# Reordering the tensor and vector engines' work in 32 transformer steps: feed-forward products in two places, second attention ahead of the turns

### What is the reference?

```python
xn = layernorm(x)
s = xn
for l in range(2):                               # two layers, 2 heads of 64
    xl = ln(s, ln1)
    q, k, v = xl @ wq + bq, xl @ wk + bk, xl @ wv + bv      # rotary factors on q and k
    s = s + softmax(q k^T / 8) v @ wo            # attention
    hid = ln(s, ln2) @ w1 + b1                   # 128 -> 512
    s = s + (hid * sigmoid(1.702 * hid)) @ w2    # feed-forward, 512 -> 128
# beside it, on xn: 64 routed experts (top 8, capacity 64) and one shared expert
h_shared = silu(xn @ wg) * (xn @ wu) @ wd
x = x + s * silu(routed + h_shared)
```

### What does the change do?

On TensorE the second unit's `hidden_out` is split: its first half (8 products) goes ahead of `attention(0)`, its second half stays behind `project(0)`. `attention(1)` goes ahead of `shared_turn` or `expert_turn`, and `project(1)` ahead of `shared_down` or `expert_down`. On VectorE `residual(0)` goes directly behind `sums(1)`, so ahead of `shared_products` or `expert_products`; `z1_late` goes ahead of `attended(0)`; in late steps `moments(0)` goes ahead of `attended(1)`, and `z2_late(n, 0)` ahead of `residual(1)`.

```diff
--- before.py
+++ after.py
@@ -591,14 +591,14 @@
                                 if f % 2:
                                     last.then_inc(s["hid"], 1)
 
-                        def hidden_out(g):
+                        def hidden_out(g, t):
                             pe.wait_ge(s["hT"], FC * (w + g) + FC)
-                            for t in range(TPU):
-                                for f in range(FC):
-                                    last = pe.matmul(pb[4 + g][:, t * C:(t + 1) * C], hT[:, g, f, t * P:(t + 1) * P],
-                                                     W0[:, lf, 1024 + f * C:1024 + (f + 1) * C],
-                                                     start=(f == 0), stop=(f == FC - 1))
-                            last.then_inc(s["y"], 1)
+                            for f in range(FC):
+                                last = pe.matmul(pb[4 + g][:, t * C:(t + 1) * C], hT[:, g, f, t * P:(t + 1) * P],
+                                                 W0[:, lf, 1024 + f * C:1024 + (f + 1) * C],
+                                                 start=(f == 0), stop=(f == FC - 1))
+                            if t == TPU - 1:
+                                last.then_inc(s["y"], 1)
 
                         def scores(g):
                             pe.wait_ge(s["qk_sb"], u + g + 1)
@@ -670,7 +670,8 @@
                         if att:
                             scores(0)
                         if ffn:
-                            hidden_out(0)
+                            hidden_out(0, 0)
+                            hidden_out(0, 1)
                         if att:
                             scores(1)
                             if early_layer:
@@ -683,29 +684,31 @@
                                 shared_hidden(n, 1)
                             else:
                                 expert_hidden(i)
+                        if ffn:
+                            hidden_out(1, 0)
+                        if att:
                             attention(0)
                             prob_turn(1)
                             project(0)
                         if ffn:
-                            hidden_out(1)
+                            hidden_out(1, 1)
                         if att:
+                            attention(1)
                             if early_layer:
                                 shared_turn(n)
                             else:
-                                pe.wait_ge(s["v_sb"], n + 1)
                                 expert_turn(i)
-                            attention(1)
                             for k, f in enumerate(fronts(n)):
                                 if k:
                                     pe.wait_ge(s["hsT"], n + 1)
                                 turn1(f, k)
+                            project(1)
                             if ffn:
                                 pe.wait_ge(s["xout"], 2 * n - 1)
                             if early_layer:
                                 shared_down(n)
                             else:
                                 expert_down(i)
-                            project(1)
                             for k, f in enumerate(fronts(n)):
                                 if f < HALF:
                                     logits(f, k)
@@ -1170,27 +1173,29 @@
                                 chosen(n, 0)
                             if PICK <= n <= KEYS:
                                 search(n, 2)
+                            for f in fronts(n):
+                                if f >= HALF:
+                                    z1_late(f)
                             attended(0)
                             if n < R_STEPS:
                                 chosen(n, 1)
                             turned(1)
                             sums(1)
+                            residual(0)
                             if early_layer:
                                 shared_products(n)
-                            for f in fronts(n):
-                                if f >= HALF:
-                                    z1_late(f)
-                            if not early_layer:
+                                attended(1)
+                                moments(0)
+                            else:
                                 expert_products(i)
-                            residual(0)
-                            attended(1)
-                            moments(0)
+                                moments(0)
+                                attended(1)
                         if ffn:
                             result(1)
                         if att:
-                            residual(1)
                             if not early_layer:
                                 z2_late(n, 0)
+                            residual(1)
                             moments(1)
                             if n < R_STEPS:
                                 weighed(n)
```

### What does the profiler show before the change?

One profiled execution on the slowest core, in us unless ns is written; L12 is line 12 of the kernel. 1 busy time (PEld: TensorE's weight loads), 2 busy tenths in 40 slices (PEclk: granted clock), 3 DMA queues, 4 the chain that ended last, 5 costly groups with the idle time before them and its releaser, 6 DMA issues. The chain is left out here.

```text
span 1299.2 us, 26388 instructions
## 1 busy us (share of the span) xinstructions
PE 1146.6 (88%) x8336; PEld 932.6 (72%) x8336; DVE 935.4 (72%) x3368; ACT 835.0 (64%) x1979; POOL 670.6 (52%) x1153
## 2 busy tenths in 40 slices
PE   5999999999999999999999984898888898599993
PEld 3887787777777777767777763676676776499993
DVE  4777787877766767676766735888888888467873
ACT  3677767556556675766666553787777876467772
POOL 4767763211222554545455542556657554447776
PEclk9999999999999999999999986999999999899997
DMA  4453343231120121121212114334343342256761
GB/s 157 151 164 111 118 137 133 86 113 60 67 109 28 37 49 37 38 50 38 43 40 47 37 14 115 92 131 149 106 147 128 126 148 106 92 179 217 235 227 58
DMA packets 131721, 133.67 MB, mean 103 GB/s; under 512 B 17654, under 2 KB 110685, under 8 KB 131600
## 3 DMA queue, kind: packets, MB, share of 16 engines
q1 hardware_dynamic: 116176, 103.25, 25.1%
q0 software_dynamic: 14848, 26.77, 7.2%
q10 hardware_dynamic: 576, 2.15, 0.4%
HBM read 67.89 MB, written 62.13 MB: 100 GB/s over the span
## 5 line engine op out<-in xcount | busy, mean ns | idle before, releaser
L1098 DVE TENSOR_REDUCE nmx<-ps 128x2 f32<-128x512 f32 x128 | 82.4, 686 | 85.1 <-PE ps L610 85.1
L828 ACT ACTIVATE big<-ps,BHS 128x256 f32<-128x256 f32 x256 | 107.2, 471 | 45.5 <-PE ps L588 44.7
L840 ACT ACTIVATE pr<-ps,nmx 128x256 f32<-128x256 f32 x256 | 117.9, 474 | 28.3 <-DVE nmx L1098 28.3
L588 PE MATMUL ps<-big,W 128*128 128x256 f32 x512 | 130.0, 399 | 1.3 <-ACT big L833 1.3
L598 PE MATMUL ps<-W,big 128*128 128x128 f32 x1024 | 131.1, 281 | 0.0
L598 PEld LDWEIGHTS ps<-W,big 128*128 128x128 f32 x1024 | 119.5, 192 | 14.2 <-ACT big L828 10.3
L2217 POOL DMA_INDIRECT out<-X,io x96 | 103.7, 1081 | 28.8 <-issue 28.8
L588 PEld LDWEIGHTS ps<-big,W 128*128 128x128 f32 x512 | 96.0, 197 | 19.4 <-ACT big L833 7.9
L420 POOL DMA_INDIRECT ffn<-big,si x64 | 93.6, 1462 | 18.0 <-issue 18.0
L379 POOL TENSOR_TENSOR big<-big,EPS 128x2 f32<-128x2 f32 x32 | 8.8, 276 | 166.8 <-DVE big L1134 166.8
L1106 DVE COPY pT<-ps 128x512 f32<-128x512 f32 x128 | 82.3, 684 | 4.4 <-PE ps L619 4.2
(11 more groups left out here) (307 smaller groups left out, 3318.5 us busy)
## 6 DMA issues: line engine op xcount, KB each, us to landing
srt<-big SPq DMA_DIRECT2D x16, 1584.0 KB, 6.3
X<-srt SPq DMA_DIRECT2D x24, 800.0 KB
big<-we SPq DMA_DIRECT2D x16, 768.0 KB, 7.2
big<-we SPq DMA_DIRECT2D x16, 384.0 KB, 3.4
X<-srt SPq DMA_DIRECT2D x24, 256.0 KB, 2.8
big<-x SPq DMA_DIRECT2D x32, 128.0 KB, 2.7
xw<-X SPq DMA_DIRECT2D x32, 128.0 KB, 1.9
ffn<-big SPq DMA_DIRECT2D x32, 128.0 KB, 2.1
```

Source lines behind the costliest of these rows:

```text
L588: last = pe.matmul(pb[2 * g + f // 2][:, f % 2 * S:(f % 2 + 1) * S], W0[:, lf, 512 + f * P:512 + (f + 1) * P], zT2[:, g, :], start=True, s ...
L828: act.activation(hT[:, g, f, :], pb[2 * g + half][:, f % 2 * S:(f % 2 + 1) * S], ACT.Silu, bias=BHS[:, lf, f:f + 1], scale=GELU).then_inc( ...
L840: last = act.activation(pr[:, g, h, t, :], pb[2 * g + h][:, t * S:(t + 1) * S], ACT.Exp, bias=nmx[:, g, h * TPU + t:h * TPU + t + 1], accu ...
L1098: last = dve.tensor_reduce(nmx[:, g, h * TPU:(h + 1) * TPU], pb[2 * g + h].rearrange("p (t k) -> p t k", t=TPU), X_AXIS, ALU.max, negate=True)
```

### What were the times without the change?

| what | value |
| --- | --- |
| time, median of 3 runs | 1299.15 us (1299.11 to 1299.89) |
| profiled execution: its own time | 1301.0 us |
| profiled execution: span of the core | 1299.2 us |
| PE busy over the span | 1146.6 us (88%) |
| DVE busy | 935.4 us (72%) |
| ACT busy | 835.0 us (64%) |
| POOL busy | 670.6 us (52%) |
| PE busy, 50 to 200 us | 145.83 of 150.00 us |
| PE busy, 200 to 400 us | 188.10 of 200.00 us |
| PE busy, 400 to 600 us | 185.47 of 200.00 us |
| PE busy, 675 to 750 us | 69.29 of 75.00 us |

### Faster or slower?

The edit cost 0.86% of the run time.

| what | value |
| --- | --- |
| changed kernel, median of 10 runs | 1312.21 us (1308.37 to 1315.05) |
| kernel before, beside it, median of 10 | 1300.16 us |
| ratio, changed to before | 1.0086 (95% interval 1.0071 to 1.0101) |
| profiled execution of the changed kernel: its own time, span | 1314.66 us, 1312.9 us |

The change makes the kernel slower by 0.86%, about 11 us; the two medians are 12 us apart. The page of the changed kernel: busy us, share of the span, instructions.

What follows compares the result with a forecast made beforehand. The layers were taken as bound by TensorE, with VectorE setting the pace at the shared turn in early steps. Early steps lose 16 us, late ones gain 15, plus 2 for errors: +3 us, 1302 us, between 1287 and 1314.

Steps and rivals of the forecast that it cites:

- Early steps, the shared turn: First 8 steps: products behind the first residual end later, TensorE waits over 1 us; 1.4 us a step, 11 us lost.
- Early steps 9 to 14: Shared rows' eviction (0.60 us) loses its cover, a 0.66 us norm wait goes; net 0.5 us a step, 3 us lost.
- The two steps between: Early steps between the first 8 and steps 9 to 14: 2 us added.
- Late steps: Attention wait filled (about 1.0 us), second norm's 1.02 us wait goes, new waits 0.7 us; 0.95 us a step, 15 us gained.
- short new waits of 0.7 us in all: Late steps: waits for expert products behind a residual, for the copy of attention 1, and at issue; 0.7 us together.
- The sum: Whole kernel: early loss 16 us less late gain 15 us, set 2 us higher, so +3 us; slower 0.46.
- errors in the early steps could only be further waits: Early steps: reason given for setting the sum 2 us higher.
- The other side: TensorE reaches shared turn later, early loss halves, late steps regain nearly all 1.65 us; about 1285 us; faster 0.34.

### Why was the prediction right in its direction and 10 us short?

The forecast was 1302 us, between 1287 and 1314, slower the likeliest; measured were 1312.21 us, +0.86%, inside the range near its upper end. The main cause of the slower time is that in steps 0 to 15 VectorE does the first residual ahead of the shared expert's products, for which TensorE then waits 1.41 us in each of steps 1 to 6 and 0.8 us in later ones (16.4 us in all, against 2.2 before): with those products alone put back ahead of the residual, and all else as changed, the kernel took 1297.53 us, 14.7 us less. The second cause is why nothing came back in steps 16 to 31: VectorE's scaling of unit 0 by the second norm (`z2_late(n, 0)`, the input of `turn2(0)`), which waits for GpSimd, now stands ahead of the second residual. With that alone put back behind it the kernel took 1302.62 us, 9.6 us less.

- **Early steps, the shared turn.** The forecast was that the residual's 1.3 us, and attention 0 starting 0.65 us later, would put the products behind the turn: 1.4 us a step and 11 us for the first eight. Measured: steps 1 to 6 take 26.6 us against 25.2, steps 7 and 0 add 0.9 and 1.3 us; 10.5 us. Right in mechanism and size.
- **Early steps 9 to 14.** Forecast +3 us, from the shared rows' eviction losing its cover (0.78 us now, at the next queries) and the products' wait (0.79 us), less a wait for the norm. Against an execution of the old order at full clock, these six steps sum to -0.2 us. The two new waits came as forecast (0.79 and 0.78 us in most of these steps), the norm's 0.66 us went, and steps 10 and 13 did lose 0.5 us each. But the attention's wait of 0.38 us, which goes here too, was left out, and in steps 9 and 14 TensorE had waited 2.05 and 1.53 us at `turn2` for VectorE; of these 1.04 us is left in step 9 and none in step 14, and both steps gain 0.5 us. The two steps between, 8 and 15, added 0.85 us, for 2.
- **Late steps: the step that failed.** Forecast: "short new waits of 0.7 us in all", so 0.95 us gained a step, 15 us. The late steps 16 to 30 gained 0.8 us together (339.16 to 338.36), with one of them at a granted clock of 0.93; with the early order put back and no such step among them they gained 0.9 us. The wait at the attention (0.64 us) did go, and the first late step did take 21.7 us. But the prediction took the norm's scale from GpSimd as ready, and looked only at TensorE's and VectorE's order. A late GpSimd step is a chain of four scatters, each of which must wait for the one before to land, and the power of `rstd2(0)` comes at the earliest 3.1 us behind the last of them (476.79 to 479.92 in the trace of the changed kernel). Before, `residual(1)` didn't wait for it, as `z2_late(n, 0)` stood behind. Put ahead, it closed a ring: last scatter, `rstd2(0)`, `z2_late(0)`, `residual(1)`, moments, `rstd2(1)`, first scatter of the next step. In the step from 462.56 to 484.99 us the four scatters start 4.59, 4.61 and 5.03 us apart, and the next first one 8.20 us behind the last, 22.43 us in all. The first two gaps are filled by GpSimd's other work, the gathers and the first norm; only the fourth scatter of this step is held up by a landing (2.75 us), and its gap is the one that varies most between steps. The ring takes 21.9 to 23.5 us in steps 17 to 30, at full clock, and TensorE is busy for 21.5 us, so the ring sets the step. The stretch from the last scatter to the next first one is 8.13 to 8.50 us in 13 of 14 steps; with `z2_late(0)` put back it is 7.17 to 8.05 us. VectorE's waits for the scales, from 430 to 740 us, rose from the first row, of the kernel before, to the second, of the changed one, as unit 0's now waits beside unit 1's:

```profile
DVE att L1079 <- POOL big L393: 13.6, 13, 1.0
```

```profile
DVE att L1082 <- POOL big L393: 33.1, 28, 3.0
```

  With `z2_late(0)` back behind the residual the steps are even at 21.88 us (14 of the 15), 0.73 us under the 22.61 of before: three quarters of the gain that was forecast.
- **The sum.** Forecast 16 less 15, set at +3. Measured by the traces: 11.2 us of loss up to step 15, 0.8 us gained behind. With the early order alone put back the kernel took 1301.47 us, a ratio of 0.9995 (0.9982 to 1.0009) to the kernel before: the late order as it was changed is worth nothing that can be measured. The early loss was put 5 us too high and the late gain 14 us too high. The direction came out of 16 less 15 and 2 us added for errors not foreseen, so that slower came true is in part luck: with the late gain as forecast and the early loss as measured the kernel would have been some 4 us faster. The remark that errors in the early steps could only be further waits did not hold, as their loss was smaller; the further waits were in the late steps.
- **The other side.** That the late steps might give back nearly all of their waits fell to the same ring, and the early loss was not halved. By its own terms (8 us lost, up to 26 us back) that case comes to about 1281 us and not 1285, and both lie under the range that was stated.

The Trainium skill, "Perfetto Trace Analysis", section Identifying the Most-Contended Engine, takes the occupancy of Vector, Scalar and GPSIMD as a fair measure of how close they are to their limit. By that measure GpSimd is far from its limit here, busy 11.8 of 22.4 us in a late step, 53%, and yet the ring through it sets the time. Of its idle time 2.75 us are for a landing, 2.98 us for VectorE, and 0.87 us stand ahead of the power of `rstd2(0)`. The section Optimization Strategy of that page asks to find the gaps of the engine one optimizes for and which instruction releases each. Done one step further, for the releaser's own gaps, that finds the ring, and the trace agrees (the 1.26 us of VectorE behind L393).

### What carries over to other kernels?

An engine that runs in program order hands every wait on to all that stands behind: before moving work that waits for a third engine ahead of work that doesn't, look at when that engine delivers once the step has become shorter, not at its slack now, and whether what it delivers for the next step hangs on the moved work; if so there is a ring, and its length is the new period. Order each engine's work by who waits for it next: in the early steps TensorE waits for the shared products, and in steps 1 to 6 no wait for the norm behind the first residual shows. A change that bundles several moves should be timed in parts. With steps 0 to 15 as before, and the late order kept but for the second norm's place, the kernel took 1289.96 us against 1302.04, 12 us less; the two moves that hurt cost about 15 and 10 us. Both of these alone put back, with the rest of the change kept, were not run together; if their gains add up the time is about 1288 us, an estimate from 1312.21, 14.7 and 9.6.

### What did the runs show that was not expected?

- The power of `rstd2(0)`, which stands behind an add and a drain, starts at the earliest 3.06 us after the last indirect scatter began in the late steps of the changed kernel (3.06 to 3.43 us in 13 of 14), and at 3.04 to 3.37 us with `z2_late(n, 0)` put back behind the residual, though the scatter itself is shown as 1.42 us and the add between the two starts as early as 1.09 us after it. In the step shown the profile puts the 0.87 us ahead of the power down to issue. What holds it was not tried.
- The time from the start of the third scatter of a step to that of the fourth, which waits for its landing, isn't constant: 5.03 us (471.76 to 476.79) in one late step of the changed kernel and 5.92 us (494.27 to 500.19) in the next. With the ring opened this gap still swings, from 3.97 to 5.46 us, and the steps are even to 0.01 us but for one; where it is closed the swings go into the time.
- Steps with a mean granted clock of 0.93 or 0.94 cost 1.15 us to 1.7 us each where their neighbours are even. Which steps they are differs between the traces: 9 and 14 before and again with the early order put back, 3 and 26 changed, 3 and 5 with `z2_late(n, 0)` put back, 12 with the shared products put first, and none with both orders put back. Step 0 shows 0.94 in all six.
